# Maxima of two score banks by one VectorE instruction in the first head group, on PSUM banks allocated as one tile

### Which function is being tuned?

```python
q, k, v = heads(xn @ Wq + bq), heads(xn @ Wk + bk), heads(xn @ Wv + bv)          # H = 16, D = 8
y  = softmax(where(causal, q @ k.T * scale, -inf)) @ v
qc, kc, vc = heads(xn @ Wcq + bcq), heads(ctx @ Wck + bck), heads(ctx @ Wcv + bcv)
y += softmax(qc @ kc.T * scale) @ vc                                             # 256 x 1601 scores per head
x  = x + tanh(g_xattn) * (merge(y) @ Wp + bp)
x  = x + tanh(g_ffn) * moe(layernorm(x))                                         # top 2 of 8 experts
```

### What does the change do?

In group 0 VectorE reduces the cross units two at a time: nothing is issued for an even unit, and for the odd one that follows, one `tensor_reduce` reads both banks (2 x 400 or 2 x 402 columns) and writes two maxima; `unit_reduced` then goes up by 2. For one instruction to reach the fourth bank as well, `ps_a` and `ps_m` become slices of one tile of four banks. The third quarter's unit in group 0 is widened from 400 to 402 columns, so that both banks of a pair have the same width. The order of the work on TensorE, the own units, and the other seven groups are as before.

```diff
+    TOGETHER = [u for u in range(NU - GROUP) if u % 2 == 1]
+
+    def chunk_of(n, u):
+
+        kc = unit_at(n, u)[3]
+        if kc == QUARTERS - 1:
+            return KEYS - LAST_W, LAST_W
+        return T + kc * QW, LAST_W if n == 0 and kc == QUARTERS - 2 else QW
...
-        ps_a = psum("ps_a", [P, BANKS, 512])
+        ps_u = psum("ps_u", [P, UNIT_BANKS, 512])
         ps_y = psum("ps_y", [P, 2, T])
-        ps_m = psum("ps_m", [P, 512])
+        ps_a, ps_m = ps_u[:, 0:BANKS, :], ps_u[:, BANKS, :]
...
                 if kind == "cross":
-                    width, k0 = (QW, T + kc * QW) if kc < QUARTERS - 1 else (LAST_W, KEYS - LAST_W)
+                    k0, width = chunk_of(n, u)
                     mm = pe.matmul(out[:, 0:width], q_n[:, i, CROSS, qt * P:(qt + 1) * P], kx[:, g, k0:k0 + width],
                                    start=True, stop=True)
...
             def reduce_unit(n, u):
 
+                if n == 0 and u + 1 in TOGETHER:
+                    return
                 number = NU * n + u
                 dve.wait_ge(unit_ready, number + 1)
...
-                if kind == "cross":
-                    out, src = max_x[:, i, qt, kc:kc + 1], src[:, 0:QW if kc < QUARTERS - 1 else LAST_W]
+                if n == 0 and u in TOGETHER:
+                    at = RING_PLACE["unit", 0, u - 1] % UNIT_BANKS
+                    nc.vector.tensor_reduce(max_x[:, i, qt, kc - 1:kc + 1], ps_u[:, at:at + 2, 0:chunk_of(n, u)[1]], AX_X,
+                                            ALU.max).then_inc(unit_reduced, 2)
+                elif kind == "cross":
+                    out, src = max_x[:, i, qt, kc:kc + 1], src[:, 0:chunk_of(n, u)[1]]
                     nc.vector.tensor_reduce(out, src, AX_X, ALU.max).then_inc(unit_reduced, 1)
```

More of the change, by code:

```diff
@@ L284, in layer @@
         ps_t = ps_y[:, :, :].rearrange("p s t -> p (s t)")
-        out_banks = [ps_o[:, n, :] for n in range(BANKS)] + [ps_m[:, :]]
+        out_banks = [ps_o[:, n, :] for n in range(BANKS)] + [ps_m]
         last_banks = [ps_o[:, 0, :], ps_o[:, 1, :]]
         score_banks = [ps_s[:, n, :] for n in range(BANKS)] + [ps_a[:, 0, :]]
-        unit_banks = [ps_a[:, n, :] for n in range(BANKS)] + [ps_m[:, :]]
+        unit_banks = [ps_a[:, n, :] for n in range(BANKS)] + [ps_m]
         def bank_of(kind, n, u=0):
-            return unit_banks[RING_PLACE[kind, n, u] % UNIT_BANKS] if (kind, n, u) in RING_PLACE else ps_m[:, :]
+            return unit_banks[RING_PLACE[kind, n, u] % UNIT_BANKS] if (kind, n, u) in RING_PLACE else ps_m
         wc_in, wa_in, wb_in, x_loaded = sem("wc_in"), sem("wa_in"), sem("wb_in"), sem("x_loaded")
@@ L757, in _ @@
             for _ in range(WARM_UP):
-                pe.matmul(ps_m[:, :], mask_q[:, :], mask_q[:, :].unsqueeze(1).broadcast_to([P, 4, P]), start=True, stop=True)
+                pe.matmul(ps_m, mask_q[:, :], mask_q[:, :].unsqueeze(1).broadcast_to([P, 4, P]), start=True, stop=True)
             pe.wait_ge(idents_set, 2)
@@ L981, in _ @@
             act.wait_ge(xnt_ps, 1)
-            act.activation(xn_t[:, :], ps_m[:, :], ACT.Copy).then_inc(xnt_done, 1)
+            act.activation(xn_t[:, :], ps_m, ACT.Copy).then_inc(xnt_done, 1)
             act.wait_ge(wa_in, DMA)
```

### Where does the old version spend its time?

How to read it: one execution, slowest core, us unless ns; L and a number is a source line. 1 busy time by engine, 2 the same in 40 slices (tenths; PEclk the granted TensorE clock), 3 DMA queues, 4 the chain that set the end, 5 groups by cost and what they waited for, 6 DMA issues and landing times.

```text
span 290.6 us, 5368 instructions; the slowest of 8 cores (288.3 to 290.6 us)
## 1 busy us (share of the span) xinstructions
PE 275.1 (95%) x1983; PEld 184.4 (63%) x1983; DVE 213.4 (73%) x570; ACT 185.1 (64%) x366; POOL 118.5 (41%) x129
## 2 busy tenths in 40 slices
PE   8979969999999999999999999999999879999993
PEld 2475946566756766766666666675455479888872
DVE  6369987998987988888887998895010174746995
ACT  1345305466855875777576666685888648988870
POOL 5296940641930950680780492140330160002451
PEclk9999989999999999999999999999999999999999
DMA  5176849203005104303300600200220000053001
GB/s 126 46 151 134 202 94 182 82 1 111 1 2 148 60 0 119 90 0 96 116 2 19 189 2 1 81 2 2 82 72 2 0 2 0 2 142 150 1 2 36
DMA packets 8693, 18.56 MB, mean 64 GB/s; under 512 B 1743, under 2 KB 4528, under 8 KB 8666
## 3 DMA queue, kind: packets, MB, share of 16 engines
q1 hardware_dynamic: 8666, 18.21, 24.1%
HBM read 11.07 MB, written 2.18 MB: 46 GB/s over the span
## 4 chain that ended last, share of the span: by engine, by line
PE 78%; DVE 16%; issue 2%; ACT 2%; POOL 0%; DVEq 0%; ACTq 0%; POOLq 0%
PE ps_s L507 20%; PE ps_y L586 16%; PE ps_a L553 10%; DVE max_x L1058 9%; PE ps_m L553 4%; PE ps_m L758 3%; PE ps_a L691 2%; PE ps_a L692 2%; PE ps_a L695 2%; DVE kx L1135 2%; PE ps_s L724 2%; PE ps_a L559 1%; PE ps_s L722 1%; PE ps_s L721 1%; PE ps_s L651 1%
## 5 line engine op out<-in xcount | busy, mean ns | idle before, releaser
L1058 DVE TENSOR_REDUCE max_x<-ps_a 128x1 f32<-128x400 f32 (+1 forms) x188 | 98.3, 567 | 11.7 <-PE ps_a L553 11.2
L894 ACT ACTIVATE probs<-ps_s 128x512 f32<-128x512 f32 x154 | 81.3, 617 | 28.0 <-PE ps_s L507 27.7
L507 PE MATMUL ps_s<-q,kx 128*128 128x512 f32 x223 | 93.6, 430 | 0.2
L553 PE MATMUL ps_a<-kx,q 128*128 128x400 f32 (+1 forms) x188 | 67.7, 377 | 3.0 <-DMA kx<-k_parts 1.7
L507 PEld LDWEIGHTS ps_s<-q,kx 128*128 128x128 f32 x223 | 41.4, 188 | 26.2 <-ACT probs L894 12.2
L1368 POOL TENSOR_SCALAR q<-q_rows,head_mask 128x512 fp32r<-128x512 f32 (+1 forms) x32 | 47.0, 1485 | 17.7 <-DMA q_rows<-q_parts 17.7
L553 PEld LDWEIGHTS ps_a<-kx,q 128*128 128x128 f32 x188 | 36.0, 192 | 13.0 <-DVE max_s L1062 4.3
L894 ACT ACTIVATE k_parts<-ps_s 128x512 f32<-128x512 f32 x69 | 36.7, 621 | 11.2 <-PE ps_s L507 11.1
L1058 DVE TENSOR_REDUCE max_x<-ps_m 128x1 f32<-128x400 f32 (+1 forms) x68 | 38.6, 568 | 6.4 <-PE ps_m L553 6.4
L1379 POOL TENSOR_SCALAR_AFFINE_SELECT probs<-probs 128x512 f32<-128x512 f32 x11 | 7.0, 637 | 73.6 <-ACT probs L894 73.6
L586 PE MATMUL ps_y<-probs,v 128*9 128x256 f32 (+1 forms) x576 | 36.9, 380 | 0.0
(11 more groups left out here) (199 smaller groups left out, 424.8 us busy)
## 6 DMA issues: line engine op xcount, KB each, us to landing
ctx_in<-in_ffn_w SPq DMA_DIRECT2D x8, 512.0 KB, 4.3
kx<-k_rows SPq DMA_DIRECT2D x12, 232.1 KB, 3.0
kx<-k_parts SPq DMA_DIRECT2D x9, 232.1 KB, 4.6
k_rows<-probs SPq DMA_DIRECT2D x3, 512.0 KB, 7.1
q_rows<-q_parts SPq DMA_DIRECT2D x21, 64.0 KB, 2.8
q<-gate_rows SPq DMA_DIRECT2D x2, 512.0 KB, 6.2
probs<-gate_rows SPq DMA_DIRECT2D x2, 512.0 KB, 7.9
ctx_in<-in_ctx_t SPq DMA_DIRECT2D x2, 406.5 KB
```

What stands on the lines that cost most here:

```text
L507: pe.matmul(out, chunk, rows, start=True, stop=True).then_inc(scores_ready, 1)
L553: mm = pe.matmul(out[:, 0:width], q_n[:, i, CROSS, qt * P:(qt + 1) * P], kx[:, g, k0:k0 + width], start=True, stop=True)
L894: act.activation(out, score_banks[score_bank(number)].rearrange("p (i n) -> p i n", n=width), ACT.Exp, scale=SCALE).then_inc(exp_done, 1)
L1058: nc.vector.tensor_reduce(out, src, AX_X, ALU.max).then_inc(unit_reduced, 1)
```

### What were the times without the change?

| what | value |
|---|---|
| time, median of 3 (range) | 293.45 us (292.75 to 294.19) |
| profiled execution: its own time, span of the slowest core | 292.27 us, 290.6 us |
| spans of the cores | 288.3 to 290.6 us |
| granted TensorE clock, by core | 0.989 to 1.000 |
| busy TensorE, VectorE, ScalarE, GpSimd | 95%, 73%, 64%, 41% |
| chain that ended last, by engine | PE 78%, DVE 16%, ACT 2% |
| all 256 reductions of cross units (L1058) | 136.9 us busy (98.3 and 38.6), 567 to 568 ns each |

### Faster or slower?

Slower: a run takes 0.65% more time than it did.

| what | before | after |
|---|---|---|
| median time | 293.62 us (15 runs) | 295.18 us (15 runs) |
| ratio after to before, 95% interval | | 1.0065 (1.0051 to 1.0080) |
| profiled execution: time, span of the slowest core | 292.27, 290.6 us | 296.15, 294.3 us |
| first cross reduction to first own unit, by core | 15.40 to 15.42 us on all eight | 17.21 to 17.24 on six, 17.36 and 17.88 on two |

The kernel is slower by 0.65%, or 0.0065 x 293.6 = 1.9 us. The ratio leaves out disturbed runs, which the medians include. It became 1.8 us longer on six of eight cores, which is about the size of the loss.

A forecast was written before the change was run, and what follows sets the result against it. The prediction took VectorE to bound the stretch of group 0's cross reductions. A saving of 1.0 us against about 1.1 us given back by the coarser ring led to 293.4 us, range 292.2 to 294.8.

The forecast's parts named there:

- 1.1 us given back: Cross units of group 0: total VectorE idle time from the coarser ring, about 1.1 us, set against 1.0 us saved.
- saved by 16 joint reductions: VectorE, group 0: the fixed part of 16 reductions goes, about 0.065 us a pair and 1.0 us in all.
- key jobs inside pairs 8-9 and 14-15: A key job delays the pair's second unit; VectorE idles about 0.3 us each time, 0.6 us together.
- value chunks, five steps from the pair 16-17 to 26-27: Units 18 to 29: a value chunk costs up to 0.05 us in each of six pairs, 0.3 us.
- fillers, pairs 28-29 and 30-31: Units 28 to 31: the filler makes the step 0.63 us and costs another 0.2 us or so.
- start, three steps: Pairs with nothing between their units: the second unit is ready in time, so no loss.
- That VectorE bounds the stretch: Kernel before: the chain of waits stays on VectorE for 14.31 us in 30 reductions; TensorE mostly waits for a bank.
- That banks come free two at a time: Coarser ring: while VectorE reads one pair for 0.89 us, TensorE must fill the other, side job included.
- the price of the key job: Units 8 and 14: second unit starts 0.71 us after the first, ends at 1.16 us, with hand-over 1.2.
- That the group's shifts would start where they did: After group 0's cross units: the shifts and all that follows keep their start within half a microsecond.
- The rival named beforehand: Second units late nearly everywhere, 0.15 us beyond the saving: 16 x 0.15 = 2.4 us, 295.9 us; chance of slower 0.14.

### Why the kernel became slower, and where the prediction went wrong

The main cause: the change hands the PSUM banks of the first group over two at a time. VectorE takes up a pair only when both banks are filled, and TensorE may refill them only when both have been reduced. Between the two units of a pair stand TensorE's other jobs, and they now delay VectorE. Where a key job of 0.86 us stands there, VectorE waits 0.8 us, twice. The stretch of the first group's cross units (from VectorE's first cross reduction to its first unit of the own keys) went from 15.4 to 17.2 us. With the old single reductions and only the hand-over made pairwise, it was 17.5 us and the kernel 0.85% slower; with the joint reduction undone and the one tile kept, it was 15.4 us and the ratio to before 0.9992.

I forecast 293.4 us (292.2 to 294.8), no change, from a saving of 1.0 us against 1.1 us given back, and put 0.14 on a slower kernel; measured were 295.2 us. Point by point, for the slowest core of the changed kernel (stretch 17.36 us), with each excess taken over VectorE's own step of 0.905 us. The starts of single reductions come from narrow windows of the timeline of that core.

| term | forecast, us | measured, us |
|---|---|---|
| saved by 16 joint reductions | 1.0 | 15.41 - 16 x 0.905 = 0.93 |
| key jobs inside pairs 8-9 and 14-15 | 0.6 | (26.22 - 24.43) + (29.77 - 28.03) - 2 x 0.905 = 1.7 |
| value chunks, five steps from the pair 16-17 to 26-27 | 0.3 | 35.81 - 30.68 - 5 x 0.905 = 0.6 |
| fillers, pairs 28-29 and 30-31 | 0.2 | 38.04 - 35.81 - 2 x 0.905 = 0.4 |
| start, three steps | 0 | 24.43 - 21.59 - 3 x 0.905 = 0.12 |
| net on the stretch | +0.1 | +1.9 |

- That VectorE bounds the stretch and that TensorE waits for banks was right for the kernel before.
- The saving was right to 0.1 us. The step of a pair is 0.905 us (0.89 forecast) where two singles take 2 x 15.41 / 32 = 0.963 (0.954 forecast). The Trainium skill, "Vector Engine (DVE) Microarchitecture Reference", section 5.2 on measured stream behaviour, gives 1.0417 ns per column plus about 75 ns per instruction once the queue overlaps. The trace agrees in kind and is a little cheaper: a step of 0.482 us for 400 columns leaves 0.482 - 400 x 0.0010417 = 0.065 us, and one of 0.905 us for 800 leaves 0.072 us.
- That banks come free two at a time, and that the side jobs between two units make the second late, was right as a mechanism.
- The step that failed is the price of the key job: "the second starts 0.71 us after the first and ends at 0.71 + 0.45 = 1.16 us". In the chain of waits the first unit, the key job and the second unit take 0.42 + 0.86 + 0.20 = 1.48 us, and VectorE idled 0.81 and 0.76 us where 0.3 each was forecast. The 0.71 us was the distance between two record starts in the timeline. The record of the second unit begins while the key job still runs; the chain of waits puts that unit behind it, at 25.94 us and not at the 25.37 us of its record. The key job, a plain fp32 matmul of 512 columns in two records, takes 0.86 us.
- A smaller error stands in every term. The forecast took VectorE's step, 0.89 us, as the time until a pair is released. The release comes at the end of the reduction, about 1.0 us after its start; the next reduction starts before that.
- That the group's shifts would start where they did, within half a microsecond, failed with it: the stretch ahead of them grew by 1.8 us on six of eight cores.

The right price of a key job stood in the trace of the kernel before, in the chain of waits at the start of the kernel, where three key jobs of the first batch element run back to back in 2.58 us, so 0.86 each:

```profile
11.90 2.58 PE ps_s L643 x6
```

The Trainium skill, "Perfetto Trace Analysis", Tensor Engine Instruction, says of a TensorE instruction that its reported start is when it begins to prefetch its data, and that its reported end is an estimate; execution on the array comes after that start. The trace fits this: the unit's record starts 0.57 us before its piece of the chain.

The Trainium skill, "FP8 and Floating Point Precision", TensorE Precision Notes, states that true fp32 goes through the array in 4 passes. The trace comes near it: 0.86 us for 512 columns is 1.68 ns a column, and a unit, whose operands are declared float32r, takes 0.19 us in the chain for 400, or 0.48 ns a column, 3.5 times less.

With pairs, four banks are two slots, and a slot is used again every second step. So the time round one slot has to fit into 2 x 0.905 = 1.81 us: VectorE's reduction up to the release, the hand-over to TensorE, the filling of both banks with the job between them, and the hand-over back. In the chains of waits, from the start of a reduction to the start of the next but one, that is:

| between the two units | reduction, hand-over, filling, hand-over, us | sum, us |
|---|---|---|
| key job | 0.99 + 0.14 + 1.48 + 0.09 | 2.70 |
| value chunk | 1.01 + 0.04 + 0.85 + 0.11 | 2.01 |
| nothing (all jobs moved behind the pairs) | 1.00 + 0.04 + 0.63 + about 0.1 | 1.77 |

A round with a key job is 0.9 us over. A round with a value chunk is 0.2 us over and lasts two steps, so 0.1 us a step, twice the 0.05 forecast. With nothing between, the sum fits, and VectorE kept its pace of 0.91 us through all value chunks but the last two, with the same jobs on TensorE. At the pair 28-29 TensorE's own work, two each of units (0.18), fillers (0.23) and chunks (0.22), is 1.26 us and thus more than a step by itself.

With about 0.85 us in the place of 0.3 us twice, the forecast would have been 293.4 + 1.1 = 294.5 us and slower, still short of the measured 295.2 us. The rest of the miss is the value chunks and the fillers, which took 1.0 us where 0.5 was forecast, and 0.12 us at the start. Moving the key jobs behind the pairs brought the stretch to 16.2 us, moving the chunks and fillers too to 15.5 us on six of eight cores (ratio 1.0013, 0.9994 to 1.0031); the same moves with single reductions changed nothing (0.9998). So even with every side job behind a pair, the saving of 0.93 us was used up by three steps that were 0.33 us too long.

The rival named beforehand, a second unit that is late nearly everywhere for 2.4 us more, had the right sign and near the right size, and the wrong distribution: two pairs carry 1.7 of the 2.9 us of excess.

What stays open is the time outside the stretch. From the first group's shift to the end it is, by core, 248.9 to 250.8 us before and 248.8 to 252.7 us after, and it varies with the core's granted clock. Over the runs behind the ratios, the cores whose mean clock was 0.998 or more have a median span of 288.2 us before (35 cores) and 290.9 us after (14 cores), 2.7 us apart, 0.9 more than the stretch explains. The same kind of core took 289.3 us with the key jobs moved, 288.4 us with all side jobs moved, and 291.5 us with single reductions handed over in pairs (3 cores): the surplus comes and goes with the loss in the stretch. In the profile of the changed kernel the two such cores also began the stretch late, at 22.2 and 22.3 us, where four of the others began at 21.2 to 21.6; whether the missing 0.9 us is this choice of cores was not tested. The slowest cores, which set the time, have median spans of 291.6 and 293.5 us, 1.9 us apart, about what the stretch grew by.

### What carries over to other kernels?

Merging two instructions of a consumer also merges two hand-overs: a ring of four buffers, in which three can be filled while one is read, becomes a ring of two, in which one can. Before doing so, add up one round of a slot: the consumer's merged instruction up to its release, the hand-overs, and all that the producer does until the slot is full again, other jobs included. Compare it with two of the consumer's merged steps; here 2.70 us with a key job between the units and 2.01 us with a value chunk met 1.81 us. It is not enough that the producer's work fits into one step: two units of 0.18 us and two value chunks of 0.22 us make 0.80 us against 0.905, and the step still grew to 1.0. Take a matmul's price from a place where such matmuls run back to back in the chain, not from the distance between two record starts.

### What did the runs show of the hardware?

- One `tensor_reduce` over two PSUM banks (128 x 2 x 400) runs at the rate of one: 0.989 us against 0.567 us, a slope of (0.989 - 0.567) / 400 = 1.06 ns a column. A step costs 0.905 us where two singles cost 0.963, so crossing into the next bank has no price that shows.
- In this stretch the granted TensorE clock fell to 0.50 on one or two cores in several kernels, with single and with paired hand-overs. Where it stayed low for about 3 us, VectorE's stretch grew by 0.5 us with single hand-overs on the one tile and by 0.1 us in the kernel before with the jobs moved; with paired hand-overs it grew by 0.7 us (17.88 against 17.22) in the changed kernel and by 0.9 us (18.42 against 17.5) with single reductions handed over in pairs. With all side jobs behind the pairs it stayed low for about twice as long, and the stretch grew by 2.3 us (17.8 against 15.5). These are seven cores in all; that a shorter lead hands more of such a dip on to the engine behind is likely and not shown.
